# Adding scatters into one DRAM row per token in a mixture-of-experts kernel

### What does this kernel compute?

```python
h = x_rotated @ W_in + b_in                      # x_rotated: x after a quaternion rotation and a spectral gate
t = h.reshape(B * S, -1)
probs = jax.nn.softmax(t @ W_gate + b_gate, axis=-1)
topv, topi = jax.lax.top_k(probs, TOP_K)         # TOP_K = 2
topv = topv / jnp.sum(topv, axis=-1, keepdims=True)
route = jnp.zeros_like(probs).at[jnp.arange(t.shape[0])[:, None], topi].set(topv)
mid = jax.nn.relu(jnp.einsum('nd,edh->neh', t, W1) + b1)
eout = jnp.einsum('neh,ehd->ned', mid, W2) + b2
moe_out = jnp.einsum('ne,ned->nd', route, eout)
out = x + moe_out.reshape(B, S, -1) @ W_out + b_out
```

### What was edited?

The two shares of every token are stored behind its row in `z_by_token` (258 words a row), so that a gather brings them along; VectorE picks the share that belongs to the row (`pick_share`) and `y_out` multiplies the result by it. `y_by_token` has one row a token, is set to zero by the SP queue, and the scatters add to it. Each scatter waits for the one before it to land. The loads of the third stage fetch one row a token; the scaling and mixing steps there are gone, and the transposes read what was loaded.

```diff
-    ybuf = nc.dram_tensor("y_by_choice", (K * N + NTILE * TS, D), f32, kind="Internal").ap()
+    DZ = D + K
+    zbuf = nc.dram_tensor("z_by_token", (N, DZ), f32, kind="Internal").ap()
+    ybuf = nc.dram_tensor("y_by_token", (N + P, D), f32, kind="Internal").ap()
 ...
+            sp.wait_ge(s_rte, 1)
+                sp.dma_start(z_t[:, :, D:DZ], route[:]).then_inc(s_rst, 16)
+            for c in range(4):
+                t = slice(c * NT // 4, (c + 1) * NT // 4)
+                sp.dma_start(y_t[:, t, :], zero[:].unsqueeze(1).to_broadcast([P, NT // 4, D])).then_inc(s_y0, 16)
 ...
-            sp.wait_ge(s_sc[0], 16 * H * ((NTILE + 1) // 2))
-            sp.wait_ge(s_sc[1], 16 * H * (NTILE // 2))
+            sp.wait_ge(s_sc, 16 * NA)
             def load(i, slot):
-                sp.wait_ge(s_z, i - (SL - 1))
+                sp.wait_ge(s_zp, i - (SL - 1))
 ...
-            def scatter(a):
-                pool.wait_ge(s_ys, a + 1)
-                for h in range(H):
-                    at = dst[:, a * H + h:a * H + h + 1]
-                    g.indirect_dma_start(out=ybuf, out_offset=bass.IndirectOffsetOnAxis(ap=at, axis=0),
-                                         in_=ysb[:, a % 2, h, :], in_offset=None).then_inc(s_sc[a % 2], 16)
+            def scatter(a, h):
+                n = a * H + h
+                if n:
+                    pool.wait_ge(s_sc, 16 * n)
+                g.indirect_dma_start(out=ybuf, out_offset=bass.IndirectOffsetOnAxis(ap=dst[:, n:n + 1], axis=0),
+                                     in_=ysb[:, a % 2, h, :], in_offset=None, compute_op=ALU.add).then_inc(s_sc, 16)
 ...
-            for a in range(NTILE):
+            for a in range(NTILE + 1):
                 if a + 2 < NTILE:
                     pool.wait_ge(s_tp, a + 1)
-                    gather(a + 2)
+                    pool.wait_ge(s_sh, a + 1)
                 if a:
-                    scatter(a - 1)
-            scatter(NTILE - 1)
+                    pool.wait_ge(s_ys, a)
+                for h in range(H):
+                    if a:
+                        scatter(a - 1, h)
+                    if a + 2 < NTILE:
+                        gather(a + 2, h)
 ...
-            def scale_first(i, slot, j):          # ScalarE, third stage
 ...
+            def copies(i, slot, j):
+                copy_mix(i, slot % 2)
 ...
+            def pick_share(a, par, j):            # VectorE, second stage
+                dve.wait_ge(s_g[par], (j + 1) * (16 * H))
 ...
+                for h in range(H):
+                    last = v.tensor_scalar(share[:, par, h:h + 1], gx[:, par, h, D:D + 1],
+                                           kslot[:, 0, bass.ds(a * H + h, 1)], None, ALU.mult)
+                last.then_inc(s_sh0, 1)
+                dve.wait_ge(s_sh0, a + 1)
+                for h in range(H):
+                    last = v.scalar_tensor_tensor(share[:, par, h:h + 1], gx[:, par, h, D + 1:D + 2],
+                                                  kslot[:, 1, bass.ds(a * H + h, 1)], share[:, par, h:h + 1],
+                                                  ALU.mult, ALU.add)
+                last.then_inc(s_sh, 1)
 ...
             def y_out(a, par):
 ...
+                last.then_inc(s_yr, 1)
+                dve.wait_ge(s_yr, a + 1)
+                for h in range(H):
+                    last = v.tensor_scalar(ysb[:, par, h, :], ysb[:, par, h, :], share[:, par, h:h + 1], None, ALU.mult)
                 last.then_inc(s_ys, 1)
 ...
-            def mix(i, slot, j):                  # VectorE, third stage
 ...
+            def finishes(i, slot, j):
+                finish(i, slot % 2)
 ...
             def mix_t(i, slot, j):                # TensorE, third stage
-                pe.wait_ge(s_z, i + 1)
+                pe.wait_ge(s_yi[slot], (j + 1) * 16)
```

More of the change, by code:

```diff
@@ L38, in moe_program @@
     OB = 8
-    zbuf = nc.dram_tensor("z_by_token", (N, D), f32, kind="Internal").ap()
-    ybuf = nc.dram_tensor("y_by_choice", (K * N + NTILE * TS, D), f32, kind="Internal").ap()
+    DZ = D + K
+    zbuf = nc.dram_tensor("z_by_token", (N, DZ), f32, kind="Internal").ap()
+    ybuf = nc.dram_tensor("y_by_token", (N + P, D), f32, kind="Internal").ap()
     ctx = ExitStack()
@@ L69, in moe_program @@
         choice_id = sb("choice_id", [P, 2, K, NT], f32)
-        pad_row = sb("pad_row", [P, NA], f32)
+        pad_row = sb("pad_row", [P, 1], f32)
         scan_keep = sb("scan_keep", [P, E, NT], f32)
@@ L108, in moe_program @@
         mx = sb("mx", [P, 8, NT], f32)
-        route = sb("route", [P, K, NT], f32)
+        route = sb("route", [P, NT, K], f32)
         cnt = sb("cnt", [P, 6, E], f32)
@@ L117, in moe_program @@
         dst = sb("dst", [P, NA], i32)
+        dtok = sb("dtok", [P, NA], f32)
         src = sb("src", [P, 2, NA], i32)
@@ L143, in moe_program @@
         RAW = KD * F
-        region = sb("region", [P, 4 * RAW + 2 * XG * D], f32)
+        region = sb("region", [P, 4 * RAW + 2 * XG * D + 2 * H * K], f32)
         raw1 = region[:, 0:2 * RAW].rearrange("p (s k f) -> p s k f", s=2, k=KD)
@@ L147, in moe_program @@
         xin = region[:, 4 * RAW:4 * RAW + 2 * XG * D].rearrange("p (s t d) -> p s t d", s=2, t=XG)
-        gx = region[:, 4 * RAW:4 * RAW + 2 * H * D].rearrange("p (s h d) -> p s h d", s=2, h=H)
-        ysb = region[:, 4 * RAW + 2 * H * D:4 * RAW + 4 * H * D].rearrange("p (s h d) -> p s h d", s=2, h=H)
+        gx = region[:, 4 * RAW:4 * RAW + 2 * H * DZ].rearrange("p (s h d) -> p s h d", s=2, h=H)
+        ysb = region[:, 4 * RAW + 2 * H * DZ:4 * RAW + 2 * H * (DZ + D)].rearrange("p (s h d) -> p s h d", s=2, h=H)
+        share = sb("share", [P, 2, H], f32)
+        kslot = sb("kslot", [P, K, NA], f32)
+        zero = sb("zero", [P, D], f32)
         midf = region[:, 0:KF * TS].rearrange("p (b c) -> p b c", b=4)
@@ L165, in moe_program @@
         xall = fin_cut(0, NT, "p (t d) -> p t d", t=NT)
[L166 to L169, removed]
+        yin = fin_cut(NT, SL * CT, "p (s t d) -> p s t d", s=SL, t=CT)
+        zt = fin_cut(NT + SL * CT, 2 * CT, "p (s t k c) -> p s t k c", s=2, t=CT, k=KD)
         s_q, s_win, s_small, s_late = sem("q_loaded"), sem("win_loaded"), sem("small_loaded"), sem("late_loaded")
@@ L222, in moe_program @@
         s_yp, s_ys = sem("y_product"), sem("y_ready")
-        s_sc = [sem(f"rows_scattered{i}") for i in range(2)]
+        s_sc = sem("rows_added")
+        s_rte, s_rst = sem("shares_ready"), sem("shares_stored")
+        s_y0 = sem("sums_zeroed")
+        s_sh0, s_sh = sem("first_share_picked"), sem("share_picked")
+        s_yr = sem("y_rescaled")
         s_yi = [sem(f"pairs_loaded{i}") for i in range(SL)]
-        s_y1 = sem("first_choice_scaled")
-        s_z = sem("choices_mixed")
         s_zp = sem("mix_transposed")
@@ L240, in moe_program @@
         z_t = zbuf.rearrange("(t p) d -> p t d", p=P)
-        y_t = ybuf[0:K * N, :].rearrange("(t p k) d -> p t k d", p=P, k=K)
+        y_t = ybuf[0:N, :].rearrange("(t p) d -> p t d", p=P)
         NG = NT // XG
@@ L334, in _ @@
             sp.dma_start(boutb[:], b_out.partition_broadcast(P)).then_inc(s_late, 16)
+            sp.wait_ge(s_rte, 1)
+            with nc.allow_non_contiguous_dma(reason="two words a token"):
+                sp.dma_start(z_t[:, :, D:DZ], route[:]).then_inc(s_rst, 16)
+            sp.wait_ge(s_const, 1)
+            for c in range(4):
+                t = slice(c * NT // 4, (c + 1) * NT // 4)
+                sp.dma_start(y_t[:, t, :], zero[:].unsqueeze(1).to_broadcast([P, NT // 4, D])).then_inc(s_y0, 16)
+            sp.dma_start(ybuf[N:N + P, :], zero[:]).then_inc(s_y0, 16)
             sp.wait_ge(s_mp, 4 * NTILE)
@@ L390, in _ @@
                    allow_small_or_imprecise_dtypes=True)
-            g.iota(pad_row[:], [[P, NA]], base=K * N + 1, channel_multiplier=1,
+            g.iota(pad_row[:], [[0, 1]], base=N, channel_multiplier=1,
                    allow_small_or_imprecise_dtypes=True)
+            g.memset(zero[:], 0.0)
             link(g.memset(scan_keep[:], 1.0))
@@ L397, in _ @@
                 pool.wait_ge(s_zc, i + 1)
-                pool.dma_start(z_t[:, 2 * i:2 * i + 2, :], zst[:, i % 4].rearrange("p (t d) -> p t d", t=2)
+                pool.dma_start(z_t[:, 2 * i:2 * i + 2, 0:D], zst[:, i % 4].rearrange("p (t d) -> p t d", t=2)
                                ).then_inc(s_zst[i % 4], 16)
@@ L431, in _, with gather @@
             link(g.tensor_scalar(kk[:, 2, :], kk[:, 1, :], -1.0, 76.0, ALU.mult, ALU.add))
-            def gather(a):
-                for h in range(H):
-                    at = src[:, 1, a * H + h:a * H + h + 1]
-                    g.indirect_dma_start(out=gx[:, a % 2, h, :], out_offset=None, in_=zbuf,
-                                         in_offset=bass.IndirectOffsetOnAxis(ap=at, axis=0)).then_inc(s_g[a % 2], 16)
-            def scatter(a):
-                pool.wait_ge(s_ys, a + 1)
-                for h in range(H):
```

(71 more changed lines are left out.)

### What did one profiled run look like?

One profiled execution on the slowest core, in us unless ns is written; L12 is line 12 of the kernel. 1 busy time (PEld: TensorE's weight loads), 2 busy tenths in 40 slices (PEclk: granted clock), 3 DMA queues, 4 the chain that ended last, 5 costly groups with the idle time before them and its releaser, 6 DMA issues.

```text
span 659.3 us, 14861 instructions
## 1 busy us (share of the span) xinstructions
PE 548.1 (83%) x4527; PEld 484.3 (73%) x4528; DVE 392.4 (60%) x704; ACT 286.1 (43%) x504; POOL 245.0 (37%) x244
## 2 busy tenths in 40 slices
PE   0898920222899999999999999999999999992887
PEld 0797820211698989999898989898989898981665
DVE  4687589994455555555555555555555555642754
ACT  2688683203444444444444434343434343521443
POOL 1022116987224343434342424242424242316700
PEclk9899675555799999999999999999999999996899
DMA  6789644200111111111111111111111111148585
GB/s 200 262 299 320 191 160 130 86 0 26 38 34 49 50 48 48 48 48 48 48 48 48 49 46 52 44 55 40 56 40 56 40 54 41 48 140 291 174 284 181
DMA packets 39467, 64.55 MB, mean 98 GB/s; under 512 B 5844, under 2 KB 27158, under 8 KB 39318
## 3 DMA queue, kind: packets, MB, share of 16 engines
q1 hardware_dynamic: 30678, 39.64, 18.7%
q0 software_dynamic: 8768, 24.65, 11.7%
HBM read 45.66 MB, written 18.61 MB: 97 GB/s over the span
## 4 chain that ended last, share of the span: by engine, by line
PE 74%; DVE 10%; DMA 8%; issue 4%; ACT 2%; SPq 2%; POOL 1%; ACTq 0%; DVEq 0%; POOLq 0%
PE bank L1004 31%; PE bank L989 11%; PE bank L990 11%; PE bank L991 11%; DMA w1s<-y_by_choice 3%; PE bank L908 3%; DMA region<-in_x 3%; PE bank L970 3%; DVE w1s L782 2%; DVE w1s L785 1%; PE bank L904 1%; PE bank L1034 1%; DVE w1s L860 1%; DMA region<-z_by_token,src 1%; POOL oha L415 1%
## 5 line engine op out<-in xcount | busy, mean ns | idle before, releaser
L559 ACT ACTIVATE region<-bank,b1p,cbits 128x256 f32<-128x256 f32 x312 | 158.9, 559 | 243.5 <-PE bank L991 168.4
L1004 PE MATMUL bank<-w2s,region 128*128 x1872 | 210.6, 273 | 0.0
L1004 PEld LDWEIGHTS bank<-w2s,region 128*128 128x128 f16 x1872 | 183.2, 98 | 20.8
L444 POOL DMA_INDIRECT y_by_choice<-region,dst x78 | 83.0, 1064 | 252.2 <-DVE region L822 240.1
L989 PE MATMUL bank<-region,w1s 128*128 128x256 f16 x624 | 172.2, 276 | 4.5 <-DVE region L811 4.5
L990 PE MATMUL bank<-region,w1s 128*128 128x256 f16 x624 | 172.2, 276 | 0.0
L991 PE MATMUL bank<-region,w1s 128*128 128x256 f16 x624 | 172.0, 276 | 0.0
L832 DVE CAST region<-region 128x512 f16<-128x512 f32 x156 | 68.7, 440 | 144.3 <-ACT region L559 133.7
L834 DVE TENSOR_TENSOR region<-region 128x512 f16<-128x512 f32 x156 | 108.0, 692 | 5.4
L437 POOL DMA_INDIRECT region<-z_by_token,src x78 | 80.1, 1026 | 30.6 <-issue 23.0
L989 PEld LDWEIGHTS bank<-region,w1s 128*128 x624 | 61.8, 99 | 12.9 <-issue 5.1
(11 more groups left out here) (175 smaller groups left out, 527.9 us busy)
## 6 DMA issues: line engine op xcount, KB each, us to landing
region<-in_L_ffn_W SPq DMA_DIRECT2D x16, 1024.0 KB, 6.8
w1s<-y_by_choice SPq DMA_DIRECT2D x16, 512.0 KB, 4.4
region<-in_x SPq DMA_DIRECT2D x8, 512.0 KB, 7.8
z_by_token<-w1s POOLq DMA_DIRECT2D x16, 256.0 KB, 5.4
w1s<-in_x SPq DMA_DIRECT2D x4, 1024.0 KB
out<-w1s SPq DMA_DIRECT2D x16, 256.0 KB, 2.9
region<-z_by_token,src POOLq DMA_INDIRECT x78
y_by_choice<-region,dst POOLq DMA_INDIRECT x78
```

What stands on the lines that cost most here:

```text
L444: g.indirect_dma_start(out=ybuf, out_offset=bass.IndirectOffsetOnAxis(ap=at, axis=0), in_=ysb[:, a % 2, h, :], in_offset=None).then_inc(s_ ...
L559: m = s.activation(midf[:, b, c * TS:(c + 1) * TS], FB[b][:, c * TS:(c + 1) * TS], ACT.Relu, bias=b1p[:, bass.ds(e, 1), f:f + 1].rearrange ...
L1004: last = mm(YB[par][:, h * D:(h + 1) * D], mids[:, par, l, b, c * TS + h * P:c * TS + (h + 1) * P], w2_at(e, w, f), start=(f == 0 and l == ...
```

### What were the times without the change?

| what | value |
|---|---|
| time, median of 3 runs | 658.56 us (655.08 to 660.20) |
| profiled execution: span (no other time of it was taken) | 659.3 us |
| TensorE matmul (PE) busy | 548.1 us, 83% |
| VectorE (DVE) busy | 392.4 us, 60% |
| ScalarE (ACT) busy | 286.1 us, 43% |
| GpSimd (POOL) busy | 245.0 us, 37% |
| mean granted TensorE clock | 0.915 |
| DMA: moved, mean rate | 64.55 MB, 98 GB/s |
| chain that ended last, by engine | PE 74%, DVE 10%, DMA 8%, issue 4% |

### What was predicted before the run?

TensorE was taken to bound the tile loop, until gathers behind scatters close a longer loop. The sum was 659 + 306 (loop) + 6 (end scatters) - 12 (output stage), about 959 us; forecast 955 us, range 850 to 1065.

### Faster or slower?

Run time went up by 52.3%.

The changed kernel takes 1001.14 us (1000.35 to 1003.80, 4 runs) against 657.62 us before (4 runs): ratio 1.5232, 95% interval 1.5172 to 1.5291. The profiled execution took 1003.8 us, with a span of 1002.0 us.

What follows compares the result with a forecast made beforehand.

Steps and rivals of the forecast that it cites:

- The loop: Tile loop: second layer, y_out, scatter landing, scatter issue, gather landing and rows_t close a loop; period 10.92 us becomes about 18.4.
- 12.7 us from the second layer's end to the gather's landing: Tile loop: y_out with multiply, scatter landing, second scatter's issue and gather, against 5.24 us of cover from the first layer.
- The result's two steps on VectorE: Tile loop, after the second layer: y_out at 0.89 us plus the new multiply, about 1.8 us together.
- The gather: Tile loop, gather of tile a+2 behind the scatters: 6.19 us at worst, 4.5 estimated in the steady state.
- the first adding scatter: Tile loop: a plain scatter lands in 3.23 us; an adding one must also read, so 4.5 us estimated.
- the second scatter's issue with its gaps: Tile loop, between the first scatter's landing and the gather: about 1.9 us.
- The clock: Tile loop: TensorE idles each period, transposes after a wait took 1.13 us instead of 0.44, so 1 us added.
- 8.5 us more a period: Tile loop: the longer period with the clock's 1 us, over some 36 tiles, adds 306 us.
- the output stage: After the tile loop: without the mix and with half the load, 57 us becomes about 45, a gain of 12.
- The drain at the end: After the tile loop: the serial scatters at the end add about 6 us.
- The other side: Not slower if gathered rows arrive within the first layer's 5.24 us: about 650 us; chances faster 0.03, same 0.02.

### Why was the prediction right, and which of its terms were off?

**What the change cost, and the cause.** The kernel went from 657.62 to 1001.14 us because the changed kernel issues the gather of tile a+2 behind the scatters of tile a-1 on GpSimd, which issues them in the order of the program. With the gathers alone put back ahead of the wait for that tile's result, and the adding scatters still one at a time, the kernel took 658.76 us, with TensorE busy for 380.00 of 380 us of the loop. With the gathers alone moved behind the scatters in the kernel before, it took 881.00 us, and the tile loop lost 223.3 of the 341.9 us that it loses in the changed kernel. The adds and the wait for each landing only lengthen the closed loop: with plain writes in place of the adds the changed kernel took 896.92 us, with two buffers and no wait between the halves of a tile 948.29 us.

**The loop.** The prediction said that second layer, `y_out`, scatter landing, second scatter's issue, gather landing and `rows_t` close a loop longer than the first layer covers, and put the time at 955 us with a range of 850 to 1065. The chain of waits of the changed kernel shows that loop link by link, 19.92 us in the period read, where a period was 10.92 before.

**Its sizes.** The prediction reckoned 12.7 us from the second layer's end to the gather's landing; one period in the middle of the loop shows 11.51. The result's two steps on VectorE took the 1.81 us that they were given (1.8). The gather was taken at 4.5 us and landed in 2.83, the first adding scatter was taken at 4.5 and landed in 3.68; the second scatter's issue with its gaps was taken at 1.9 and took 0.27 + 1.70 + 0.30 = 2.27, and 0.88 us between the result and the first scatter was not counted.

**The clock, the term that was off the most.** The prediction added 1 us a period for it. In the period read, the transposes of the gathered rows (`rows_t`) and the second layer took 8.41 us in place of 5.68, 2.73 more: TensorE had done nothing in the 6.30 us ahead of them and was granted 0.50 (1.2 GHz) for about the first 5 us after that; in the next period it had done 0.07 us of work in as long a stretch, and the low clock lasted nearly 6 us. Over the run TensorE's busy time rose from 548.1 to 646.0 us, which is 2.7 us for each of 36 periods. The prediction had only the transposes after a wait to go by (1.13 us for 0.44), and so charged them and little of the second layer. The Trainium skill, "TensorE: Matmul & The Clock Gate", section "Loop structure matters more than you think", says that the loop nest decides whether matmuls keep the full clock. The traces agree: 1.00 in the loop with the gathers first, 0.79 with them behind.

**The sum.** 8.5 us more a period over 36 periods made 306 us; the loop lost 341.9, or 9.5 a period. The chain came out shorter and the clock's loss longer than reckoned, which partly cancelled: that the loop's sum is off by only 35.9 us is in part luck. Of the outer terms, the output stage was put at 12 us won and won 14.4. The drain at the end was put at 6 us more and cost 13.1 more. When TensorE was done, four scatters had still to land, one after another, as the second layers of the last two tiles end within 10.64 us; and two scatters took 7.82 and 6.72 us in place of 3.83 while the residual was being loaded. With plain writes in place of the adds, scatters at the same place took 7.23 and 5.69 us in place of 2.42, so the add is not what slows them; that the residual's load does is not shown, as no run moved it. The start, 2.1 us later, was not counted. The prediction's terms add up to 959 us, and its forecast of 955 gives no reason for the 4 us between.

**The other side.** The prediction named what would have to hold for the kernel not to be slower: that the gathered rows still arrive within the first layer's 5.24 us, so that about 650 us remain. The kernel with the gathers put back first does that in its loop (435.2 us, 435.6 before). It came to 658.76 and not 650: its output stage wins 13.4 us, but the drain takes 12.2 and the later start 3.1.

### What carries over to other kernels?

On an engine that issues in order, ask of every transfer what stands ahead of it: a prefetch behind a wait for the current result is no prefetch, and the loop it closes can be summed from rows of the trace before anything is built. When the bound engine then stalls in every period, add what it loses in clock after each stall, for all the work that runs at the low clock and not only for the first instruction. A transfer that must go one at a time can fit into a busy loop for nothing and still cost at the end, where nothing covers it.

### What did the runs show of the hardware?

An adding indirect scatter of 128 rows of 1 KB kept GpSimd for 1.67 us on average in the changed kernel (1.61 with the gathers put back first); the same scatter as a plain write took 1.04 us. In the middle of the changed kernel's loop the adding one landed 3.8 us after its issue began (median), the plain write in its place within 2.70 us. At the very end, where the waits show the landing itself, the adding one took 3.84 us and the plain one 2.41.

Adding also occupied the DMA engines longer for the same bytes. The queue of GpSimd's transfers in the changed kernel, and with plain writes in place of the adds (packets, MB, time of the packets as a share of 16 engines' span):

```profile
q0 software_dynamic: 16256, 24.73, 14.1%
q0 software_dynamic: 8768, 24.73, 9.0%
```

The spans are 1002.0 and 899.9 us, so this is 141 us against 81. With the gathers put back first, the engines' busy share in the loop was 0.31 at 48 GB/s, against 0.16 at 48 GB/s in the same stretch of the kernel before, whose scatters are plain.

The Trainium skill, "DMA: Bandwidth & Descriptors", section "Rules for kernel authors", says that an accumulating transfer reads its destination and writes it later with nothing holding the bytes in between, and that one is to wait for the earlier transfer. No run here took that wait away on one buffer.
